# Loading the next image after the keys' round trip instead of before it, in a two-layer attention kernel

## The chip, the cores and the metric

The kernel runs on one core of a Trainium2 chip. The metric is device time in microseconds of one execution. Five things work side by side and meet at semaphores: TensorE (PE), VectorE (DVE), ScalarE (ACT), GpSimd (POOL, unused here) and SyncE (SP), which only issues DMAs. Each has one instruction stream that it follows strictly in order: an instruction that waits holds up everything written behind it on the same engine.

## The reference

Eight images `x` of 256 channels by 32x32 pixels go through two attention layers. Layer 0 normalizes over channels, makes queries, keys and values for 8 heads of 32, adds a position bias (from a small MLP) to the scores, takes the softmax, applies it to the values, projects and adds the input. Layer 1 is an attention with one head on the result.

```python
xn = (x - mean) / jnp.sqrt(var + EPS) * gamma        # over channels
q, k, v = split(einsum('oc,bcn->bon', w_qkv, xf))    # 8 heads of 32
sim = einsum('bhdi,bhdj->bhij', q, k) * scale + bias[None]
out = einsum('bhij,bhdj->bhdi', softmax(sim), v)
x = einsum('oc,bcn->bon', w_out, out) + residual
...
f, g, hh = Wf x + bf, Wg x + bg, Wh x + bh           # layer 1
attn = softmax(einsum('bno,bom->bnm', f, g), axis=2)
return gamma * einsum('bci,bij->bcj', hh, attn) + x
```

## The kernel before, in words

The images are a loop over `b` = 0 to 7. The 8 heads are two groups, `g` = 0 and 1, of four. Each group of each image has two phases. The rows phase has 32 slots (`m` = 0 to 31), each with one row tile: a 128x1024 block of scores made by two matmuls (L617, L618), to which DVE adds the bias and takes the maximum (L1037), and which ACT turns into a sum of exponentials (L836). The columns phase has 32 steps of two matmuls (L638), a bias addition (L1051), an exponential (L853), and after every second step four pairs of products with the values (L665).

Everything else is laid between these tiles by the tables at L191 to L216: an entry `(slot, kind, argument)` puts a piece of work behind the tile of that slot on the engine that has it. PE makes the row tile of slot `m` first and then the pieces of slot `m`. Work for the next image `b+1` runs inside image `b`. The entries that matter here, all in the rows phase of group 0:

- `q` at slots 3 to 6 and `k` at 11 to 14: the projections of group 1. `high_k` (ACT, 14) and `low_k` (DVE, 16) split the keys into two parts in the tile `st`.
- `proj` at 14 to 21: layer 0's output projection of the image before, absent in image 0.
- `mean` at 20 to 23: four pieces of the channel mean of image `b+1`, read from `xn`. Its first piece waits for the load of `xn`. It stands on PE behind row tile 20 and `proj` 6.
- `centre` at 23 (DVE, L903), `square` at 24 (ACT, L724), `var` at 27 to 30 (PE, reads `st`), then `rstd` and `norm`.

Row tiles alternate between two places in PSUM, so PE can be two row tiles ahead of DVE.

Queries and keys take a round trip through HBM to be laid out by head. `q_out` and `k_out` (L335) store `st`, 1 MiB; `q_in` (L348, six DMAs of 256 KB) and `k_in` (L362, three DMAs of 512 KB) wait for that store and read it into 32 partitions at a time of `q_stack` and `k_stack`. All DMAs are issued by SP, in the order of `element` at L400, and go through one queue. `k_out` for group 1 waits for `low_k` of slot 16, and `k_in` waits for that store. The load of the next image, 1 MiB into `xn` (L407), waits until the last readers of the old `xn` (`v` at slots 4 to 11 and `k` at 11 to 14) are done.

Of the kernel before, what the change touches and what calls it, by code (L numbers as in the profile page):

```python
# [25 lines left out]
def two_layer_attention(nc, x, gamma, w_qkv, w_out, w0, b0, w1, b1, w2, b2,  # L26
# [24 lines left out]
    with ExitStack() as ctx:  # L51
# [131 lines left out]
        def need(eng, name, b, n):  # L183
            value = b * per_batch[name] + n
            if value > 0:
                eng.wait_ge(SEMS[name], value)
# [110 lines left out]
        def split(g, t, half=NHALF - 1):  # L297


            return (1 - t) * NHALF + half + 1 if g == 0 else 2 * NHALF + t + 1  # L300
# [4 lines left out]
        def _(sp):  # L305
# [28 lines left out]
            def through_dram(dram, store_sem):  # L334
                sp.dma_start(dram.ap().rearrange("l h d n -> (h d) l n"), st[:].bitcast(F32)).then_inc(store_sem, 16)  # L335

            def q_out(b, g):
                need(sp, "lo_ready", b, split(g, 0))
                need(sp, "q_loaded", b, g * Q_DMAS)
                through_dram(q_dram, q_stored)  # L340

            def q_in(b, g, done):

                need(sp, "q_stored", b, 16 * (g + 1))
                need(sp, *done)
                for r, part in enumerate((0, 0, 1)):
                    for half in range(NHALF):
                        sp.dma_start(q_stack[r * HD:(r + 1) * HD, g, half].bitcast(F32),  # L348
                                     q_dram.ap()[part, :, :, half * HALF:(half + 1) * HALF]
                                     .rearrange("h d n -> d h n")).then_inc(q_loaded, 16)  # L350

            def k_out(b, g):
                need(sp, "lo_ready", b, split(g, 1))
                need(sp, "k_loaded", b, g * K_DMAS)
                through_dram(k_dram, k_stored)

            def k_in(b, g):

                need(sp, "k_stored", b, 16 * (g + 1))
                need(sp, "s_mm", b - 1, (g + 1) * SN)  # L360
                for r, part in enumerate((0, 1, 0)):
                    sp.dma_start(k_stack[r * HD:(r + 1) * HD, g].bitcast(F32),  # L362
                                 k_dram.ap()[part].rearrange("h d n -> d h n")).then_inc(k_loaded, 16)

            def shift_to_stack(b, g, r):

                need(sp, "rows_ready", b, g * NHALF + r + 1)
                for part in range(2):
                    sp.dma_start(q_stack[KS + part:KS + part + 1, g, NHALF - 1 - r].bitcast(F32)
                                 .rearrange("p h (t n) -> p (h t) n", n=P),  # L370
                                 shift_rows[part * HM:(part + 1) * HM, r, :].bitcast(F32)).then_inc(rows_loaded, 16)

            def residual_in(b):
                need(sp, "y_stored", b, 0)
                sp.dma_start(x1[:], x_dram[b]).then_inc(res_loaded, 16)

            def result_out(b):
                need(sp, "y_ready", b, KC * NHALF)
                sp.dma_start(out_dram[b], x1[:]).then_inc(y_stored, 16)
# [20 lines left out]
            def element(b, first, last):  # L400
                q_out(b, 1)
                q_in(b, 1, ("s_mm", b, 0))
                if not last:

                    need(sp, "v_mm", b, NT)
                    need(sp, "qk_mm", b, split(1, 1))
                    sp.dma_start(xn[:], x_dram[b + 1]).then_inc(x_loaded, 16)  # L407
                k_out(b, 1)
                k_in(b, 1)
                for r in range(NHALF):  # L410
                    shift_to_stack(b, 0, r)
                if not last:
                    k_out(b + 1, 0)
                    k_in(b + 1, 0)
                for r in range(NHALF):
                    shift_to_stack(b, 1, r)
                if not first:
                    result_out(b - 1)
                if not last:
                    q_out(b + 1, 0)  # L420
                    q_in(b + 1, 0, ("s_mm", b, SN))
                residual_in(b)

            batches(element)
            result_out(B - 1)
            sp.wait_ge(y_stored, 16 * B)
# [689 lines left out]
```

## Time and profile before

| | us |
|---|---|
| Median of 3 runs | 1826.01 |
| Lowest and highest | 1825.38, 1826.04 |
| The profiled execution, its own time | 1826.01 |
| Its span in the trace | 1824.2 |

The mean granted clock of TensorE in the profiled execution is 0.928 of full speed. PE is busy for 89% of the span, DVE for 82%, ACT for 76%. In the trace the lines of one engine can be read as a list in order of time: start, duration, instruction, and in brackets how long the engine sat idle before it and on what. Of a DMA the profile tells when SP issued it and how long it took from there to landing.

### The profile page before, as it was taken

Reading aid. Unit: us, or ns where it says so; the run is one execution under the profiler, and the core shown is the slowest. Engines: PE = TensorE matmul, PEld = TensorE weight load, DVE = VectorE, ACT = ScalarE, POOL = GpSimd, SP = SyncE. Lnnn points to the kernel's source line nnn. Section 1 sums busy time; section 2 is a strip of 40 time slices with the busy share of each in tenths; the row PEclk is TensorE's granted clock in tenths of the full one; section 3 lists DMA queues with packets and bytes.
Section 4 is the critical chain, followed back from the end, with each engine's and each line's share of the span. In section 5 each row is a group of like instructions: output and inputs, shape, how many; then the busy total and the mean of one; then the engine's idle time right before and its main releaser. Section 6 shows DMA issues by size and latency. Waiting matters only on the chain.

```text
span 1824.2 us, 18855 instructions
## 1 busy us (share of the span) xinstructions
PE 1617.4 (89%) x6033; PEld 762.3 (42%) x6033; DVE 1498.5 (82%) x2217; ACT 1387.4 (76%) x2043; POOL 0.2 (0%) x4
## 2 busy tenths in 40 slices
PE   6635889989998999989998999989998999989988
PEld 2123333535444453534444353534444353535424
DVE  4226889889898989889898989889898988889853
ACT  1215888888788888878888787878788787889753
POOL 0000000000000000000000000000000000000000
PEclk8657878999999999999999999999999999989999
DMA  1298022502034102502034102502034111500000
GB/s 59 57 207 211 1 59 70 151 1 58 16 113 116 51 9 83 159 3 58 4 125 116 47 13 74 158 12 59 1 111 133 36 23 63 144 15 1 26 22 23
DMA packets 59031, 122.48 MB, mean 67 GB/s; under 512 B 22507, under 2 KB 25131, under 8 KB 58923
## 3 DMA queue, kind: packets, MB, share of 16 engines
q1 hardware_dynamic: 58932, 121.28, 24.3%
q8 instruction: 48, 0.79, 0.2%
q14 instruction: 51, 0.41, 0.1%
HBM read 78.66 MB, written 44.13 MB: 67 GB/s over the span
## 4 chain that ended last, share of the span: by engine, by line
PE 51%; DVE 24%; issue 17%; DMA 3%; ACT 3%; SPq 2%; DVEq 0%; ACTq 0%
DVE biased L1037 13%; PE psum L563 9%; PE psum L638 9%; PE psum L665 8%; PE psum L617 6%; PE psum L443 5%; DVE biased L1051 5%; PE psum L618 4%; PE psum L486 3%; PE psum L520 2%; PE psum L496 1%; SPq L387 1%; DMA q_parts<-st 1%; ACT probs L853 1%; DVE probs L971 1%
## 5 line engine op out<-in xcount | busy, mean ns | idle before, releaser
L1037 DVE CUSTOM_DVE_ANT_0 biased<-psum,bias_lines_sb 128x1024 f32<-128x1024 f32 x512 | 617.0, 1222 | 161.4 <-PE psum L618 125.0
L836 ACT ACTIVATE biased<-biased,nmax 128x1024 f32<-128x1024 f32 x512 | 587.2, 1147 | 144.0 <-DVE nmax L1037 139.9
L1051 DVE TENSOR_TENSOR biased<-psum,bias_lines_sb 128x1024 f32<-128x1024 f32 x512 | 598.4, 1218 | 43.5 <-PE psum L638 32.5
L853 ACT ACTIVATE probs<-biased 128x1024 f32<-128x1024 f32 x512 | 536.5, 1056 | 127.1 <-DVE biased L1051 107.5
L638 PE MATMUL psum<-q_stack,k_stack 98*128 98x512 f32 x1024 | 393.6, 492 | 38.8 <-DVE nmax L1037 16.2
L617 PE MATMUL psum<-k_stack,q_stack 96*128 96x512 f32 x512 | 331.3, 647 | 89.5 <-DVE nmax L1037 48.4
L638 PEld LDWEIGHTS psum<-q_stack,k_stack 98*128 98x128 f32 x1024 | 179.2, 201 | 326.8 <-issue 152.8
L665 PE MATMUL psum<-probs,vT 128*32 128x512 f32 x2048 | 283.0, 622 | 6.1 <-DVE st L926 3.9
L617 PEld LDWEIGHTS psum<-k_stack,q_stack 96*128 96x128 f32 x512 | 100.2, 196 | 274.0 <-DVE nmax L1037 175.2
L618 PE MATMUL psum<-k_stack,q_stack 96*128 96x512 f32 x512 | 212.1, 414 | 0.0
L563 PE MATMUL psum<-probs 128*128 128x512 f32 x384 | 186.6, 592 | 0.0
L618 PEld LDWEIGHTS psum<-k_stack,q_stack 96*128 96x128 f32 x512 | 102.7, 201 | 50.6 <-issue 47.3
L486 PE MATMUL psum<-xn,wqkvT 128*128 128x512 f32 x128 | 77.3, 698 | 26.3 <-DVE st L920 15.3
L836 ACT ACTIVATION_READ_ACCUMULATOR biased<-biased,nmax 128x1 f32 x512 | 96.1, 188 | 0.0
L563 PEld LDWEIGHTS psum<-probs 128*128 128x128 f32 x384 | 72.6, 189 | 46.4 <-issue 36.1
L665 PEld LDWEIGHTS psum<-probs,vT 128*32 128x32 f32 x2048 | 42.4, 109 | 101.3 <-issue 74.4
L784 ACT ACTIVATE probs<-probs,nmax 128x1024 f32<-128x1024 f32 x48 | 54.9, 1144 | 16.4 <-DVE probs L983 15.6
L443 PE MATMUL psum<-xn,wqkvT 128*128 128x512 f32 x128 | 66.8, 603 | 0.0
L496 PE MATMUL psum<-wqkvT,xn 128*128 128x256 f32 x256 | 65.7, 378 | 0.0
L532 PE MATMUL psum<-whT,x 128*128 128x256 f32 x256 | 65.5, 380 | 0.0
L508 PE MATMUL psum<-o,woutT 128*128 128x512 f32 x128 | 64.4, 593 | 0.8 <-ACT o L805 0.8
L563 PE MATMUL psum<-o,probs 128*128 128x512 f32 x128 | 64.8, 592 | 0.0
(86 smaller groups left out, 1148.2 us busy)
## 6 DMA issues: line engine op xcount, KB each, us to landing
k_stack<-k_parts SPq DMA_DIRECT2D x48, 512.0 KB, 7.3
q_stack<-q_parts SPq DMA_DIRECT2D x96, 256.0 KB, 5.7
k_parts<-st SPq DMA_DIRECT2D x16, 1024.0 KB, 4.5
q_parts<-st SPq DMA_DIRECT2D x16, 1024.0 KB, 3.9
xn<-in_x_dram SPq DMA_DIRECT2D x8, 1024.0 KB, 8.2
x<-in_x_dram SPq DMA_DIRECT2D x8, 1024.0 KB, 9.1
out_dram<-x SPq DMA_DIRECT2D x8, 1024.0 KB, 4.1
bias_lines_sb<-bias_lines SPq DMA_DIRECT2D x32, 240.0 KB, 23.7
```

Of the source, the lines that this page charges most:

```text
L443: mm = pe.matmul(psum[0:rows, bank + half, :], lhsT(k), src[:, k, half * HALF:(half + 1) * HALF], start=(k == 0), stop=(k == KC - 1))
L486: mm = pe.matmul(psum[:, bank, :], wqkvT[:, k, t * C:t * C + P], xn[:, k, half * HALF:(half + 1) * HALF], start=(k == 0), stop=(k == KC - 1))
L496: mm = pe.matmul(psum[:, 4 + arg % 2, 0:C], xn[:, k, arg * P:(arg + 1) * P], wqkvT[:, k, 2 * C:3 * C], start=(k == 0), stop=(k == KC - 1))
L563: mm = pe.matmul(psum[:, 4 + 2 * c + half, :], hs[:, t % HS, c * P:(c + 1) * P], attn1[t % 3][:, half * HALF:(half + 1) * HALF], start=(t ...
L617: pe.matmul(psum[:, bank, :], lhsT, back(keys, 0, HALF, N), start=True, stop=True)
L618: pe.matmul(psum[:, bank + 1, :], lhsT, back(keys, HALF, HALF, N), start=True, stop=True).then_inc(SEMS["a_mm"], 1)
L638: mm = pe.matmul(psum[:, bank + i, :], k_stack[:, g, 2 * j + i, t * P:(t + 1) * P], q_stack[:, g, NHALF - 1 - half, 2 * j + i, ::-1], star ...
L665: mm = pe.matmul(psum[h * HD:(h + 1) * HD, 4 + half, :], vT[:, t, (g * HG + h) * HD:(g * HG + h + 1) * HD], probs[:, ((q - PV_LAG) * HP + ...
L836: nc.scalar.activation(biased[:, m % BIASED, :], biased[:, m % BIASED, :], ACT.Exp, scale=-1.0, bias=nmax[:, m:m + 1], accum_out=rowsum[:, ...
L853: nc.scalar.activation(probs[:, n % P_SLOTS], biased[:, n % BIASED, :] .rearrange("p (i n) -> p i n", i=2), ACT.Exp).then_inc(SEMS["probs_ ...
L1037: nc.vector.tensor_tensor_reduce(biased[:, m % BIASED, :], pair(bank_of(g, first, ("rows", m))), bias_lines[:, g * HG + h, a0:a0 + N], -1. ...
L1051: nc.vector.tensor_tensor(biased[:, n % BIASED, :].rearrange("p (i n) -> p i n", i=2), psum[:, bank:bank + 2, :], bias_lines[:, g * HG + 2 ...
```

## The change

In SP's order for an image, the load of the next image moves from before `k_out` and `k_in` of group 1 to behind them. Its two waits move with it. No other line changes, and nothing changes on the other engines.

```diff
             def element(b, first, last):
                 q_out(b, 1)
                 q_in(b, 1, ("s_mm", b, 0))
+                k_out(b, 1)
+                k_in(b, 1)
                 if not last:
 
                     need(sp, "v_mm", b, NT)
                     need(sp, "qk_mm", b, split(1, 1))
                     sp.dma_start(xn[:], x_dram[b + 1]).then_inc(x_loaded, 16)
-                k_out(b, 1)
-                k_in(b, 1)
                 for r in range(NHALF):
                     shift_to_stack(b, 0, r)
```

On SP, this is the place in image 0; the same move stands in each of images 1 to 6, seven in all (image 7 loads nothing). L335 is the store of the keys, L362 their reading back, L348 that of the queries, L369 the next DMAs on SP.

```order
 L348 DMA q_stack<-q_parts 32x4x512 [waits q_stored]
 L348 DMA q_stack<-q_parts 32x4x512 x5
-L407 DMA xn<-in_x_dram 128x2x1024 [waits qk_mm,v_mm]
 L335 DMA k_parts<-st 128x2x1024 [waits k_loaded,lo_ready]
 L362 DMA k_stack<-k_parts 32x4x1024 [waits k_stored]
 L362 DMA k_stack<-k_parts 32x4x1024 x2
+L409 DMA xn<-in_x_dram 128x2x1024 [waits qk_mm,v_mm]
 L369 DMA q_stack<-shift_rows 1x16x128 [waits rows_ready]
```

The load (now L409) stands behind two more waits of SP, `lo_ready` and `k_stored`, and behind four more DMAs.

## Rows read from the trace of the kernel before

**Rows 1.** The page, section 1: busy time of each engine.

```profile
PE 1617.4 (89%) x6033; PEld 762.3 (42%) x6033; DVE 1498.5 (82%) x2217; ACT 1387.4 (76%) x2043; POOL 0.2 (0%) x4
```

**Rows 2.** Timeline of SP's queue, images 1 and 2: start, duration, DMA.

```profile
349.92 0.38 SPq L335 DMA_DIRECT2D k_parts<-st  x1
...
547.09 2.69 SPq L348 DMA_DIRECT2D q_stack<-q_parts  x6
550.87 0.39 SPq L407 DMA_DIRECT2D xn<-in_x_dram  x1
556.40 0.38 SPq L335 DMA_DIRECT2D k_parts<-st  x1
561.36 1.27 SPq L362 DMA_DIRECT2D k_stack<-k_parts  x3
```

**Rows 3.** The page, section 6: KB each, median us from issue to landing.

```profile
xn<-in_x_dram SPq DMA_DIRECT2D x8, 1024.0 KB, 8.2
```

**Rows 4.** Line L443: weight loads of the mean, image 2, then images 1 to 6.

```profile
L443 PEld LDWEIGHTS psum<-xn,mean_w x8: 188/188/192, 560.3 to 566.2; 128*128 128x128 f32 x8
L443 PEld LDWEIGHTS psum<-xn,mean_w x48: 187/188/192, 353.8 to 1389.7; 128*128 128x128 f32 x48
```

**Rows 5.** Timeline of DVE in image 2: row tiles 21 and 24.

```profile
563.06 1.22 DVE L1037 CUSTOM_DVE_ANT_0 biased<-psum,bias_lines_sb 128x1024 f32<-128x1024 f32 x1
...
569.96 1.22 DVE L1037 CUSTOM_DVE_ANT_0 biased<-psum,bias_lines_sb 128x1024 f32<-128x1024 f32 x1
```

**Rows 6.** Windows in image 2: granted clock, DMA share and GB/s stand last.

```profile
core 0: us, PE busy (x) PEld busy (x) DVE busy (x) ACT busy (x) POOL busy (x), PEclk, DMA share, GB/s
548.50:556.00 7.50, 7.50 (x24) 4.17 (x23) 6.36 (x12) 6.60 (x10) 0.00 (x0) 1.00 1.04 230
556.00:560.50 4.50, 3.75 (x11) 1.67 (x10) 4.36 (x13) 3.29 (x8) 0.00 (x0) 1.00 1.01 413
```

**Rows 7.** Timeline of SP's queue, image 7, which loads no next image.

```profile
1587.02 0.38 SPq L335 DMA_DIRECT2D k_parts<-st  x1
1590.92 1.25 SPq L362 DMA_DIRECT2D k_stack<-k_parts  x3
```

**Rows 8.** Windows in image 7, while the keys are read back.

```profile
1592.00:1599.20 7.20, 5.28 (x15) 2.52 (x16) 6.86 (x13) 5.87 (x10) 0.00 (x0) 0.92 1.00 212
```

**Rows 9.** Timeline of SP's queue, end of image 1: the residual's load behind `q_in`.

```profile
515.81 2.70 SPq L348 DMA_DIRECT2D q_stack<-q_parts  x6
518.55 0.43 SPq L375 DMA_DIRECT2D x<-in_x_dram  x1
```

**Rows 10.** Line L375 at 518.55: its time from issue to landing.

```profile
DMA to landing us min/median/max: 9.0/9.0/9.0
```

**Rows 11.** Timeline of SP's queue in image 0, same place as rows 2.

```profile
159.01 0.39 SPq L407 DMA_DIRECT2D xn<-in_x_dram  x1
159.50 0.41 SPq L335 DMA_DIRECT2D k_parts<-st  x1
170.62 1.27 SPq L362 DMA_DIRECT2D k_stack<-k_parts  x3
```

**Rows 12.** Timeline of PE in image 0, slot 20, the mean's first matmul.

```profile
168.24 1.22 PE L443 MATMUL psum<-xn,mean_w 128*128 128x512 f32 x1 [6.11 <-DMA xn<-in_x_dram]
```

**Rows 13.** Timeline of DVE in image 0: row tile 24.

```profile
179.59 1.22 DVE L1037 CUSTOM_DVE_ANT_0 biased<-psum,bias_lines_sb 128x1024 f32<-128x1024 f32 x1
```

**Rows 14.** Windows in image 0 after that wait, columns as in rows 6.

```profile
168.20:171.20 3.00, 2.96 (x5) 1.73 (x6) 0.00 (x0) 0.00 (x0) 0.00 (x0) 0.50 0.54 217
...
174.60:177.60 3.00, 2.86 (x9) 1.38 (x9) 2.65 (x5) 1.68 (x5) 0.00 (x0) 1.00 1.04 216
```

**Rows 15.** Timeline of PE in image 0: first row tile after the longest wait.

```profile
118.12 0.79 PE L617 MATMUL psum<-k_stack,q_stack 96*128 96x512 f32 x1 [23.70 <-DMA q_stack<-q_parts]
```

**Rows 16.** Windows after that wait, columns as in rows 6.

```profile
124.70:130.70 6.00, 5.96 (x10) 3.19 (x11) 4.39 (x7) 4.80 (x8) 0.00 (x0) 0.54 1.02 222
```

**Rows 17.** Timeline of PE, image 2: group 1's first row tile.

```profile
628.99 0.47 PE L617 MATMUL psum<-k_stack,q_stack 96*128 96x512 f32 x1 [0.68 <-DVE biased L1051]
```

## The prediction

> **What bounds the kernel now.** I read the page first: PE is busy for 89% of the span and DVE for 82% [rows 1], so in the middle of an image there is next to no idle time in which a new wait could hide. Then SP's queue, since only SP's order changes. In image 2 the load of the next image is issued at 550.87 and the store of the keys at 556.40; SP stood idle between them, waiting for the DVE piece `low_k` of slot 16 [rows 2]. So the load does not hold the store back at present, except in the DMA engines. Then the reader of the load: the mean's first weight load on PE starts at 560.3 [rows 4], while the load lands 8.1 to 8.3 us after its issue [rows 3], at about 559.0. PE did not wait; the load has 1.3 us in hand. Images 1 to 6 repeat this: in image 1 the mean starts 3.9 us after the store of the keys (353.8 against 349.92), in image 2 also 3.9 us (560.3 against 556.40) [rows 2, 4].
>
> Last, the DMA windows, for what the queue does. While `q_in` is read back the 16 engines are fully busy at only 230 GB/s; right after it they move 413 GB/s for 4.5 us, which is the image's load and then the store, 1 MiB each [rows 6]. The load thus went in its turn, behind what had been issued before it, and took some 2.5 us of engine time.
>
> **The change, step by step.** Nothing is removed or added. One DMA of 1 MiB per image, seven in all, moves behind one store, three reads and two waits of SP.
>
> *Issue.* The store stays at 556.40, as it waits for `low_k`. With no load ahead of it in the DMA engines it should land as in image 7, which has none: `k_in` is issued 3.90 us after the store (1590.92 less 1587.02) [rows 7], instead of 4.96 us (561.36 less 556.40) [rows 2]. So `k_in` starts at 560.30, and with its three DMAs at 1.27 us SP reaches the load at 561.6. That is already past the 560.3 at which PE wants the data.
>
> *Landing.* The load now stands behind 1.5 MiB of `k_in`. In image 7 these reads keep the engines full from 1.1 us to 8.3 us after their issue, at 212 GB/s (1592.0 to 1599.2) [rows 7, 8]. From 560.30 that ends at 568.6. The load's own 1 MiB takes 2.5 us at 413 GB/s [rows 6], to 571.1, and landing follows 0.5 to 0.9 us behind the last byte. A second way to the same number: the residual's load, issued right behind the 1.5 MiB of `q_in`, lands at 518.55 + 9.0 = 527.6, which is 11.7 us after `q_in` began to be issued at 515.81 [rows 9, 10]; from 560.30 that gives 572.0. I take 571.7, between 571.3 and 572.3.
>
> *The new wait.* PE stands at the mean's first piece from 560.3 to 571.7: 11.4 us. Behind it in PE's order are the last `proj` pieces, row tile 21 and all later ones. DVE and ACT can finish tiles 19 and 20, which PE has already made, and then have nothing. Tile 21 starts on DVE at 563.06, back to back with the tile before [rows 5], so there is no slack there to eat the wait. In image 0 the store of the keys is issued at 159.50 right behind the load, and the load is late even now: PE waits 6.11 us for it, to 168.24 [rows 11, 12]. There the load and the store exchange places in the queue, so the store lands at about 168.2 and the load another 11.4 us later, 179.6. PE's restart moves from 168.2 to 179.6: 11.4 us again. Seven times 11.4 is 79.8 us.
>
> *The clock.* Image 0 shows what follows such a wait. After it the granted clock is 0.50 (the level of 1.2 GHz) at 168.2 to 171.2, and 1.00 (2.4 GHz) again at 174.6 [rows 14]. From the mean's start to DVE's tile 24 it takes 179.59 less 168.24 = 11.35 us in image 0 [rows 12, 13], and 569.96 less 560.3 = 9.66 us in image 2, whose clock is full [rows 4 to 6]. The difference is 1.7 us, though image 0 has two matmuls of `proj` less in that stretch; I add 0.6 us for those at half clock: 2.3 us for each of images 1 to 6, 13.8 us. Image 0 has this cost already. The bounds for an image are 0 (full clock, PE refills its lead of two tiles) and 5 us (the clock still at half for 6 us at 124.7 to 130.7, after the longest wait of 23.7 us) [rows 15, 16]. I take the nearer case, the wait of 6.11 us on the same instruction.
>
> The Trainium skill, TensorE: Matmul & The Clock Gate, Part 1, says of such a ramp that it is under 1% of a typical kernel's span and not worth fitting. By that the sum would leave out the clock's term and be 1905.8 us. The trace agrees with the size for one wait, 2.3 us, but there would be six of them.
>
> *What could be gained.* `k_in` is read back 1.06 us sooner in images 1 to 6 and some 2.4 us sooner in image 0. Its first reader is group 1's first row tile, at 628.99 in image 2, released by DVE and not by a DMA [rows 17], and some 59 us after the reads end. I cost it at nothing; the row loops of group 0 hide it.
>
> *Sum.* 79.8 + 13.8 = 93.6 us on the profiled execution's own 1826.01, which is also the median of the runs shown: 1919.6. I say 1919.
>
> **The rivals.**
>
> *A: the wait is shorter, because the load does not queue behind all of `k_in`.* Either the 16 engines take the load in between, or `k_in` runs faster alone than I think. If the load shared the engines evenly with `k_in` it would need 5 us instead of 2.5 from 562.5 on, land near 568.2, and PE would wait 7.9 us. For it: three reads in flight leave some room in the queue, as busy engines at 212 GB/s are not at the 413 of the store. Against: the step from 230 to 413 GB/s at 556 is sharp [rows 6], and the residual's load behind `q_in` took 9.0 us [rows 10]. Time: 7 x 7.9 + 13.8 = 69.1, so 1895.
>
> The Trainium skill, DMA: Bandwidth & Descriptors, Anatomy of one DMA, fits a DMA from the gpsimd queue as 2.0 us plus bytes at 436 GB/s. If `k_in` followed that rule, its 1.5 MiB would pass in 3.6 us and the load would land about 8 us after 560.30, for a wait of 8.0 us: the same 1895 or so as rival A. The trace speaks against it with 212 GB/s for these reads.
>
> *B: the clock costs more.* With 11.4 us of standing instead of 6.11, and a half-rate stretch like the one of 124.7 to 130.7, the longer ramp costs 5 us for each of six images, or further dips follow in `var` behind it. For it: the wait is nearly twice that of image 0. Against: in image 0 the clock was at half all through its wait as well, so it can't fall lower. Time: 79.8 + 30, so 1936.
>
> *C: not slower.* The mechanism would be the cover of PE's stand: the load's place at slot 20 would be late by less than its 1.3 us plus PE's lead of two row tiles, about 3.9 us together, and `k_in`'s 1.06 us would be worth something. For it: only that SP's queue gets the keys out sooner. Against: SP can't issue before 561.6, and no load in this trace landed in under 8.0 us. It decides if the load lands by 564. Its price would be 6 x 1.06 + 2.4 = 8.8 us of gain at best: 1817.
>
> *D: the wait is there, but half of it is given back*, because DVE works off its backlog of two tiles meanwhile (2 x 1.22 us in each image) and PE later outruns it. Against: PE at half clock is the slower of the two after the restart, and DVE starts tile 21 today without idling. Time: 93.6 less 17, so 1902.
>
> **How the numbers follow.** The forecast has 0.70, A 0.11, B 0.09, D 0.07, C 0.03. The forecast's own bounds are 7 x 0.5 us for the landing and 6 x 1.5 us for the clock: 1907 to 1932. To hold 8 in 10 I reach to A and most of the way to B: 1894 to 1936. A measurement of this kernel tells about 0.2% from no change, 3.7 us. All cases but C are slower by far more, so slower has 0.97; C is faster or the same, 0.015 each.
>
> **What would show it.** In the changed profile SP issues `k_in` 3.9 us after the store and the load 1.3 us after that, ahead of the shift DMAs; the load lands about 10 us after its issue. The waits list PE on the DMA of `xn` seven times, 11 us each in images 1 to 6 and about 17.5 us in image 0, some 85 us in all, and nothing on `k_stack`. The granted clock drops to half in slot 20 of every image. The forecast is wrong if the load lands before 568 in image 2, if PE's wait there is under 9 us, or if the spacing of the images (206 us now between stores of the keys) grows by less than 10 or more than 17 us.

## The result and the profile after

The changed kernel takes 1922.42 us (median of 4 runs, 1921.68 to 1923.93) against 1825.7 us for the kernel before (median of 4). The ratio is 1.0532, with a 95% interval of 1.0513 to 1.055: 97 us slower. The forecast was 1919, in a range of 1894 to 1936.

Where the 97 us are can be read from the store of group 1's keys (L335), which SP issues once per image, in slot 16 of group 0's rows phase. The spans of the two traces are 1921.2 and 1824.2 us.

| stretch between stores of the keys | before | after | more |
|---|---|---|---|
| start to image 0 | 159.50 | 158.18 | -1.3 |
| image 0 to image 1 | 190.42 | 202.91 | 12.5 |
| image 1 to image 7, six images | 1237.10 | 1323.05 | 86.0 |
| image 7 to the end | 237.2 | 237.1 | -0.1 |

So each of images 1 to 6 takes 14.3 us more, and hardly anything is given back anywhere. The waits say what that is. Who waited, for what, us in total, times, longest:

```profile
PEld psum L443 <- DMA xn<-in_x_dram: 94.5, 7, 19.1
PE psum L443 <- DMA xn<-in_x_dram: 88.8, 7, 18.4
```

Before, the same two lines had one wait each, in image 0 [rows 12]:

```profile
PEld psum L443 <- DMA xn<-in_x_dram: 6.8, 1, 6.8
PE psum L443 <- DMA xn<-in_x_dram: 6.1, 1, 6.1
```

PE now waits at the mean's first piece in all seven images: 19.1 us in image 0 and (94.5 - 19.1) / 6 = 12.6 us in the others, counted at the weight load. The busy times hardly move (before: [rows 1]):

```profile
PE 1631.9 (85%) x6033; PEld 767.3 (40%) x6033; DVE 1499.9 (78%) x2217; ACT 1388.3 (72%) x2043; POOL 0.2 (0%) x4
```

With the same 6033 instructions PE is busy for 14.5 us longer; DVE adds 1.4 us and ACT 0.9.

The chain of work that ended last, in image 2 (start, us, what), shows the path that the load now stands on:

```profile
579.85 1.15 DVE st L916
581.01 3.88 DMA k_parts<-st
584.91 0.30 SPq L362
...
586.26 11.00 DMA xn<-in_x_dram
597.26 0.04 issue
597.30 2.07 PE psum L443 x2
```

The steps are `low_k` on DVE, the store, the issue of the reads, the load, and then the mean. The load lands 11.0 us after its issue [rows 3: 8.2], and its issue is 5.25 us after the store's, where it used to be 5.5 us ahead of it. In the queue's timeline (answering [rows 2]):

```profile
581.01 0.38 SPq L335 DMA_DIRECT2D k_parts<-st  x1
584.91 1.25 SPq L362 DMA_DIRECT2D k_stack<-k_parts  x3
586.26 0.39 SPq L409 DMA_DIRECT2D xn<-in_x_dram  x1
```

PE in slots 20 to 22 of the same image, idle time before in brackets:

```profile
584.49 1.02 PE L508 MATMUL psum<-o,woutT 128*128 128x512 f32 x2
597.30 2.07 PE L443 MATMUL psum<-xn,mean_w 128*128 128x512 f32 x2 [11.79 <-DMA xn<-in_x_dram]
598.39 1.42 PE L617 MATMUL psum<-k_stack,q_stack 96*128 96x512 f32 x1
...
600.03 1.91 PE L508 MATMUL psum<-o,woutT 128*128 128x512 f32 x2
601.73 1.21 PE L443 MATMUL psum<-xn,mean_w 128*128 128x512 f32 x2
```

A pair of matmuls of this size took 1.02 us before the wait (L508). Behind it a pair takes 2.07 us (L443) and 1.91 us (L508). DVE, tiles 21 and 24 (answering [rows 5]):

```profile
600.38 1.23 DVE L1037 CUSTOM_DVE_ANT_0 biased<-psum,bias_lines_sb 128x1024 f32<-128x1024 f32 x1 [12.63 <-PE psum L618]
...
608.83 1.22 DVE L1037 CUSTOM_DVE_ANT_0 biased<-psum,bias_lines_sb 128x1024 f32<-128x1024 f32 x1
```

Tile 21, which used to follow its forerunner at once, comes after 12.63 us of idling. And the windows of that stretch, with granted clock, DMA share and GB/s last (answering [rows 6, 8, 14]):

```profile
585.50:594.10 8.60, 0.01 (x1) 0.00 (x0) 2.25 (x5) 2.48 (x4) 0.00 (x0) 0.67 0.98 205
594.10:596.50 2.40, 0.00 (x0) 0.00 (x0) 0.00 (x0) 0.00 (x0) 0.00 (x0) 0.50 0.89 357
...
599.40:600.40 1.00, 1.00 (x3) 0.77 (x3) 0.02 (x1) 0.00 (x0) 0.00 (x0) 0.50 0.00 0
600.40:602.40 2.00, 2.00 (x4) 0.67 (x2) 1.64 (x3) 0.00 (x0) 0.00 (x0) 0.58 0.00 0
602.40:604.40 2.00, 2.00 (x9) 1.00 (x7) 0.58 (x2) 1.09 (x2) 0.00 (x0) 1.00 0.00 0
```

First the slow reads of `k_in` at 205 GB/s, then the rest of the load at 357; the clock falls while PE stands and is back at about 602.2, 5 us after the restart.

### The profile page after: what moved, and what is told of

Same layout as the page of the kernel before. It is cut to its first block, busy times and chain, and to the rows that moved or that the text cites. A ratio compares the mean times of both kernels' runs of the same rounds, so it can differ in the third digit from the quotient of the medians.

```text
span 1921.2 us, 18855 instructions
## 1 busy us (share of the span) xinstructions
PE 1631.9 (85%) x6033; PEld 767.3 (40%) x6033; DVE 1499.9 (78%) x2217; ACT 1388.3 (72%) x2043; POOL 0.2 (0%) x4
## 4 chain that ended last, share of the span: by engine, by line
PE 48%; DVE 22%; issue 16%; DMA 8%; ACT 3%; SPq 3%; DVEq 0%; ACTq 0%
DVE biased L1037 12%; PE psum L563 9%; PE psum L638 8%; PE psum L665 7%; PE psum L443 6%; PE psum L617 5%; DVE biased L1051 5%; DMA xn<-in_x_dram 4%; PE psum L618 4%; PE psum L486 3%; DMA k_parts<-st 2%; PE psum L520 1%; PE psum L496 1%; SPq L387 1%; PE psum L508 1%
## 5 line engine op out<-in xcount | busy, mean ns | idle before, releaser
L617 PE MATMUL psum<-k_stack,q_stack 96*128 96x512 f32 x512 | 336.3, 657 | 88.0 <-DVE nmax L1037 47.6
L618 PE MATMUL psum<-k_stack,q_stack 96*128 96x512 f32 x512 | 213.9, 418 | 0.0
L443 PE MATMUL psum<-xn,mean_w 128*128 128x512 f32 x64 | 44.1, 786 | 88.8 <-DMA xn<-in_x_dram 88.8
L779 ACT CAST shift_rows<-psum 32x128 fp32r<-32x128 f32 x32 | 7.9, 245 | 107.0 <-PE psum L602 107.0
L508 PE MATMUL psum<-o,woutT 128*128 128x512 f32 x128 | 68.6, 627 | 0.8 <-ACT o L805 0.8
L443 PE MATMUL psum<-xn,wqkvT 128*128 128x512 f32 x128 | 66.3, 599 | 0.0
```

Of the source, the lines that this page charges most:

```text
L443: mm = pe.matmul(psum[0:rows, bank + half, :], lhsT(k), src[:, k, half * HALF:(half + 1) * HALF], start=(k == 0), stop=(k == KC - 1))
L508: mm = pe.matmul(psum[:, 4 + j % 2, :], woutT[:, gg, c * P:(c + 1) * P], o[:, gg, half * HALF:(half + 1) * HALF], start=(gg == 0), stop=(g ...
L617: pe.matmul(psum[:, bank, :], lhsT, back(keys, 0, HALF, N), start=True, stop=True)
L618: pe.matmul(psum[:, bank + 1, :], lhsT, back(keys, HALF, HALF, N), start=True, stop=True).then_inc(SEMS["a_mm"], 1)
```

## The experiments

The theory is that PE's wait is the load's landing, which is set by what lies ahead of it in the one DMA queue and by when SP reaches it; each wait then costs some half-rate clock. The rivals are that only SP's waits matter, or only the queue, that the clock costs nothing, and that other images give something back.

**e1_between.** The load goes between the store and the reads. The cut is against the changed kernel.

```diff
                 k_out(b, 1)
-                k_in(b, 1)
                 if not last:
                     ...
                     sp.dma_start(xn[:], x_dram[b + 1]).then_inc(x_loaded, 16)
+                k_in(b, 1)
```

> The load of the next image stands between the store of the keys and their reading back. My theory (PE's wait is the load's place in the DMA queue): the load is issued 0.4 us after the store, its 1 MiB follows the store's 2.5 us, it lands 6.7 us after the store was issued, and PE waits 2.8 us in images 1 to 6, of which its lead over DVE hides 1 us; image 0 loses 2.5 us. Sum about 14 us: 1839 us, or 1852 if each short wait also costs the clock 2 us. Rival one (the cost in the changed kernel is the reading back alone, the store ahead is free): 1826. Rival two (any load behind the store is as late as in the changed kernel): 1922.

Measured: 1859.49 us, ratio 1.0187 (1.0172 to 1.0202). Of the 97 us, 63 are gone once the reads, and SP's wait for the store, stand behind the load instead of ahead of it. But it is 7 us over my higher figure. The load lands 7.4 us after its issue (median), not 6.3, and PE waits (35.3 - 9.9) / 6 = 4.2 us per image:

```profile
PEld psum L443 <- DMA xn<-in_x_dram: 35.3, 7, 9.9
```

An image takes 5.1 us more than before. PE's lead of two tiles hides none of it, and the clock falls at this short wait as well: in image 2 PE idles 3.39 us, and the window at the restart has a granted clock of 0.50:

```profile
569.20:572.00 2.80, 2.77 (x5) 1.54 (x6) 0.00 (x0) 0.15 (x2) 0.00 (x0) 0.50 1.04 208
```

So both rivals fall, and a size of mine too.

**e2_wait_only.** The load stays ahead of the store, as in the kernel before, but SP waits first for what the store waits for. The cut is against the kernel before.

```diff
                     need(sp, "v_mm", b, NT)
                     need(sp, "qk_mm", b, split(1, 1))
+                    need(sp, "lo_ready", b, split(1, 1))
                     sp.dma_start(xn[:], x_dram[b + 1]).then_inc(x_loaded, 16)
                 k_out(b, 1)
                 k_in(b, 1)
```

> The load stands ahead of the store of the keys, as in the kernel before, but SP first waits for the same semaphore as the store does. The load is then issued 5.5 us later than before, with an empty queue ahead of it. My theory (what lies in the queue sets the landing): it lands 4.0 us after its issue instead of 8.1, within 0.5 us of when PE wants it, and the time is 1826 to 1829 us. Rival (each us of later issue counts, whatever lies in the queue): 5.5 us less the 1.3 us in hand are 4.2 us for each of six images, so 1851 us.

Measured: 1842.4 us, ratio 1.0091 (1.0076 to 1.0107). Between the two. The load lands 6.5 us after its issue, sooner than the 8.2 behind the reads of the queries, but not in the 4.0 I had taken from the stores; PE waits 2.8 us per image and an image takes 3.5 us more.

```profile
DMA to landing us min/median/max: 6.3/6.5/8.9
```

**e8_store_later** was made for that miss: as e2_wait_only, with one more wait ahead of the store.

```diff
                     sp.dma_start(xn[:], x_dram[b + 1]).then_inc(x_loaded, 16)
+                    need(sp, "x_loaded", b + 1, 16)
                 k_out(b, 1)
```

> As e2_wait_only, but SP lets the store of the keys wait until the load has landed, so nothing at all shares the DMA engines with the load. e2_wait_only took 6.5 us from issue to landing where 4.0 were expected, and PE waited 2.8 us per image. Theory (two causes: a load alone takes 4.9 us, as the last residual's load in the kernel before shows, and the store issued 0.5 us behind it takes engine time from it for the rest): it lands in 4.9 us, PE waits 1.2 us, and the time is about 1833 us. Rival (the store is innocent, a load of the next image takes 6.5 us from an idle queue): 1842 us, as e2_wait_only.

Measured: 1831.14 us, ratio 1.004 (1.0026 to 1.0054), and

```profile
DMA to landing us min/median/max: 4.8/4.9/9.2
```

Both causes hold. A load alone takes 4.9 us, and a store issued 0.5 us *behind* it makes it 6.5. PE waits (14.7 - 6.8) / 6 = 1.3 us per image. Between the stores of images 1 to 6 an image takes 1.35 us more (image 7 is left out, as its store has no load to wait for). The five differ among themselves, from 0.3 us less to 2.5 us more, so this is a rough figure; the medians of the runs are 7.0 us apart, 1.2 us for each of six images.

**e4_small_keys.** The changed kernel, with 1 MiB less in the reads ahead of the load. In images 1 to 7 it leaves out most of two of the three reads of the keys of group 1, so only its time means anything.

```diff
                 for r, part in enumerate((0, 1, 0)):
+                    cols = 16 if b and g and r else N
-                    sp.dma_start(k_stack[r * HD:(r + 1) * HD, g].bitcast(F32),
+                    sp.dma_start(k_stack[r * HD:(r + 1) * HD, g, :, 0:cols].bitcast(F32),
                     ...
```

> The changed kernel, but in images 1 to 7 the second and third reading back of the keys for group 1 fetch 16 of 1024 columns, so 0.5 MiB stands ahead of the load instead of 1.5 MiB, while SP's order and waits are the same; the keys of those images are left incomplete. My theory: the queue ahead is shorter by 1 MiB at about 200 GB/s, 5.2 us, and PE's wait in images 1 to 6 falls from 12.4 to about 7 us: 1922 less 31, about 1891 us. Rival (the wait is set by when SP reaches the load, after the store has landed): no change, 1922 us.

Measured: 1892.39 us, ratio 1.0366 (1.0351 to 1.0382), as forecast. In image 2 SP issues the load 5.25 us after the store, exactly as in the changed kernel:

```profile
578.62 0.38 SPq L335 DMA_DIRECT2D k_parts<-st  x1
582.52 1.25 SPq L363 DMA_DIRECT2D k_stack<-k_parts  x3
583.87 0.39 SPq L410 DMA_DIRECT2D xn<-in_x_dram  x1
```

yet the load lands in 6.0 us instead of 11.0 (medians of the seven), and PE's wait is (64.8 - 18.7) / 6 = 7.7 us instead of 12.6. That is 5 us for 1 MiB of reads: the bytes ahead count, not only the moment of issue. What is left, 7.7 us, is the later place together with the 0.5 MiB of reads still ahead of the load. By the 4.9 us of a load alone (e8_store_later) those take 1.1 us of the 6.0, so the place alone costs some 6.6 us, an estimate.

**e3_warm.** Constant matmuls ahead of PE's wait, in the changed kernel. PE's other wait at this place, for `lo_ready`, moves ahead of them. Here `b` is the image that the mean is made for, so the matmuls also run in image 0.

```diff
+                        need(pe, "lo_ready", b - 1, split(1, 1))
+                        for _ in range(24 if b else 0):
+                            pe.matmul(psum[0:P, 6, :], mean_w[:], wqkvT[:, 0, 0:HALF], start=True, stop=True)
                         need(pe, "x_loaded", b, 16)
-                        need(pe, "lo_ready", b - 1, split(1, 1))
```

> The changed kernel, with 24 matmuls of constants into an unused place of PSUM ahead of PE's wait for the load, so that PE works for some 10 us of its wait of 12 us. The wait itself stays. My theory (about 2 us of the 14.3 us that each of images 1 to 6 loses are matmuls at half clock after the wait): the granted clock stays at 1.00 behind the wait and the time falls by 10 to 13 us, to about 1911 us. Rival (these 2 us are PE and DVE refilling their lead, and the clock costs nothing): 1922 us.

Measured: 1963.89 us, ratio 1.076 (1.0742 to 1.0778). My filler was too long: each product is two matmuls in the trace, 48 in all, and the mean started when they ended, not when the load had landed.

```profile
596.83 20.76 PE L454 MATMUL psum<-wqkvT,mean_w 128*128 128x512 f32 x48
617.43 1.02 PE L443 MATMUL psum<-xn,mean_w 128*128 128x512 f32 x2
```

It tells nothing of the clock's price, so it was repeated at half the length.

**e7_warm_short.** `range(12 if b else 0)` in the same place.

> As e3_warm, but with 12 products instead of 24: the trace of e3_warm showed each as two matmuls, 20.8 us in all, longer than the wait they were to fill. Twelve take 10.4 us of the 12.4 us that PE waits in images 1 to 6, so the wait on the load stays and only the clock changes. Theory (about 1.9 us per image is half clock after the wait): 1922 less 11, about 1911 us. Rival (the clock costs nothing, the rest is the lead of PE over DVE being made up): 1922 us.

Measured: 1911.28 us, ratio 1.0469 (1.0455 to 1.0483).

```profile
586.37 10.46 PE L454 MATMUL psum<-wqkvT,mean_w 128*128 128x512 f32 x24
598.04 1.13 PE L443 MATMUL psum<-xn,mean_w 128*128 128x512 f32 x2 [1.22 <-DMA xn<-in_x_dram]
598.61 0.80 PE L619 MATMUL psum<-k_stack,q_stack 96*128 96x512 f32 x1
```

The load still releases the mean (1.22 us of idling, then 1.13 us for its pair instead of 2.07), and the windows behind it show a granted clock of 1.00:

```profile
597.00:600.00 3.00, 1.96 (x6) 1.15 (x7) 0.22 (x1) 0.00 (x0) 0.00 (x0) 1.00 0.01 4
```

An image takes 218.7 us instead of 220.5. Work without use made the kernel 11 us faster than the changed one: the clock's share of the loss is 1.8 us for each of six images. The 12.5 us that an image still takes more than before are the wait. In image 0, where the wait is longer, 7.1 us of idling are left behind these matmuls, and the mean's first pair takes 2.07 us again, so nothing is gained there.

**e6_image0.** The change in image 0 alone (`if b == 0:` ahead of the load, `if b > 0:` behind it).

> The change made in image 0 alone; images 1 to 6 keep the order of the kernel before. Theory (the waits simply add, one per image, and image 0 costs 11 to 12 us, all of it wait, since its clock was at half already): 1825 plus 11, 1836 us. Rival (later parts of image 0 or the images behind it give some of the wait back): under 1832 us.

Measured: 1837.53 us, ratio 1.0064 (1.0051 to 1.0077), 12.4 us more. The stores of images 0 and 1 are 202.9 us apart, as in the changed kernel, and the later images are at 205.5 to 207.2 us as before. So the loss of image 0 stands by itself and is not made up later.

**e5_early.** The kernel before, with the load moved the other way. The cut is against the kernel before.

```diff
                 q_out(b, 1)
-                q_in(b, 1, ("s_mm", b, 0))
                 if not last:
                     ...
                     sp.dma_start(xn[:], x_dram[b + 1]).then_inc(x_loaded, 16)
+                q_in(b, 1, ("s_mm", b, 0))
                 k_out(b, 1)
```

> The kernel before with the load moved the other way: behind the store of the queries but ahead of their reading back. It is issued at the same time as before (its own two waits end at slot 14), but no longer has the 1.5 MiB of reads of the queries ahead of it. From the runs so far a load into an idle queue lands 6.4 us after its issue. Theory (the load's place in the queue is what PE feels): in image 0 it lands before PE wants it at 162, so the wait of 6 us there goes, and images 1 to 6 stay as they are, since they did not wait: 1819 us. Rival (image 0 is held by other things as well, so the wait moves elsewhere, or the queries' reads come too late): 1825 us or more.

Measured: 1817.12 us, ratio 0.9956 (0.9944 to 0.9969), faster than the kernel before by 8.0 us. In image 0 SP issues the load at 147.96 instead of 159.01 [rows 11], since it no longer stands behind the reads, which have to wait for their store:

```profile
140.26 0.38 SPq L335 DMA_DIRECT2D q_parts<-st  x1
147.96 0.39 SPq L406 DMA_DIRECT2D xn<-in_x_dram  x1
155.35 2.71 SPq L348 DMA_DIRECT2D q_stack<-q_parts  x6
```

and PE starts the mean without a wait:

```profile
160.63 0.63 PE L618 MATMUL psum<-k_stack,q_stack 96*128 96x512 f32 x1
161.06 1.91 PE L443 MATMUL psum<-xn,mean_w 128*128 128x512 f32 x2
```

In my expectation I had put the issue at the same time as before; that was wrong for image 0. Images 1 to 6 keep their length (206.3 us on the mean, before 206.2). The two profiled spans are 6.8 us apart, and 5.8 us of that lie ahead of the store of the keys of image 1 (344.11 instead of 349.92).

**e9_lines_later.** e5_early, and half of the 32 loads of the bias lines behind the first shift DMAs of image 0.

```diff
-            for h in range(G * HG):
+            lines_in(0)
...
                 for r in range(NHALF):
                     shift_to_stack(b, 0, r)
+                    if first and r == 0:
+                        lines_in(1)
```

> e5_early, and the 16 loads of the bias lines for the heads of group 1 move from the start of the program to behind the first shift DMAs of image 0. In the kernel before all 32 stand in the queue ahead of the store of the queries of image 0, which lands 15.7 us after its issue, so that ScalarE waits 6.4 us for it and PE 7.8 us behind. Theory (the place in the queue sets this wait too): the store lands in about 4 us, the wait of PE goes, and the time is 1817 less 8, about 1809 us. Rival (something else holds image 0 then, or the later lines are missed at group 1): 1817 us or more.

Measured: 1812.51 us, ratio 0.9932 (0.992 to 0.9945), 12.4 us faster than the kernel before by that ratio, 8 of them from e5_early. Against e5_early the reads of the queries of image 0 are issued at 148.68 instead of 155.35, and the longest idle time of PE between slots 14 and 20 falls from 7.20 us to

```profile
153.51 0.72 PE L622 MATMUL psum<-k_stack,q_stack 96*128 96x512 f32 x1 [1.54 <-DVE nmax L1042]
```

The gain by the medians, 4.6 us over e5_early, is less than the 8 I had expected. The two profiled spans differ by 7.3 us (1817.4 and 1810.1), but the profiled execution of e5_early was the longest of its five, 2.1 us above their median, so the medians are the better measure.

## Why the prediction was right, and where it was off

*The issue* held to the tenth. `k_in` is issued 3.90 us after the store, the load 1.35 us later (forecast 1.3).

*The landing* was sized too small, and it is the term that missed by most. It was to be 11.4 us after `k_in` was issued (560.30 to 571.7); it is 12.35 us (584.91 to 597.26). The 16 engines are taken for 11.0 us by the reads and the load together (585.5 to 596.5), where the steps had 9.7. In the first 8.6 us they moved 1.76 MB at 205 GB/s. That is 0.19 MB more than the 1.57 MB of the reads, so a little of the load goes in between. The reads themselves are hardly later for it: their times from issue to landing are, in image 2 of the changed kernel and in image 7 of the kernel before, where no load stands behind them,

```profile
DMA to landing us min/median/max: 5.2/7.2/9.1
```

```profile
DMA to landing us min/median/max: 5.2/7.3/9.0
```

The slowest read is issued 0.9 us after the first, so the last of the reads lands 9.9 us after the issue of `k_in` even with nothing behind it. The prediction had ended them at 8.3 us, where the engines stop being full [rows 8]. How much of the miss comes from this, and what else makes the two together take longer, stays open. Between a load and a store, e8_store_later against e2_wait_only shows that what is issued behind takes engine time from what is ahead. The queue is in turn, but not strictly.

*The new wait* came on the same instruction in all seven images, 12.6 us instead of 11.4 in images 1 to 6. In image 0 the restart moved from 168.24 to 179.66, 11.4 us, as forecast, but by two misses that cancel:

```profile
167.17 1.25 SPq L362 DMA_DIRECT2D k_stack<-k_parts  x3
179.66 2.07 PE L443 MATMUL psum<-xn,mean_w 128*128 128x512 f32 x2 [18.36 <-DMA xn<-in_x_dram]
```

The store had landed by 167.17, where the prediction had 168.2, and the mean restarts 12.5 us behind that instead of 11.4. The step from image 0 to image 1 still cost 12.5 us, because the image began 1.3 us earlier up to the store. The waits had 79.8 us in the sum; measured, they are 6 x 12.6 = 75.6 and 11.4 for image 0, 87.0. Of each 12.6 us some 0.3 are no loss: counted from the store of the keys, the mean's first weight load starts 16.25 us after it on the mean of images 1 to 6, instead of 3.92, which is 12.3 us later. With the 1.9 us of the clock this is the 14.3 us of an image, near enough.

*The clock* was sized too large: 2.3 us for an image, of which 1.7 came from the rows and 0.6 was my addition. From the restart to tile 24 DVE takes 608.83 - 597.26 = 11.57 us against 9.66, 1.9 us, and e7_warm_short gives 1.8 us by taking the clock's fall away. The runs show 11.1 us for the whole term, the difference of e7_warm_short and the changed kernel, 0.6% of the time. The Trainium skill, TensorE: Matmul & The Clock Gate, Part 1, says of a kernel's first matmuls, before the full clock is granted, that the penalty is under 1% of a typical span; the prediction read this as leaving the term out. The 11.1 us are under that 1% too, and still a ninth of the loss.

The two misses have opposite signs, 7 us too little for the waits and 3 us too much for the clock, which is why 93.6 stands so near 97.0. That is luck: the number was better than its terms.

*Nothing gained* was right: no wait of PE for a load of `k_stack` appears in either trace. *Rival A* (a shorter wait, 1895) falls with the 11.0 us of landing, and e4_small_keys shows what it would have looked like. *Rival B* (the clock costs 5 us) falls with the 1.9 us. *Rival C* (not slower) falls with the waits. One of the arguments against it was wrong as it stood: a load did land in under 8.0 us in the trace of before, the residual's last one at 1731.58, in 4.9 us. *Rival D* (half given back) falls with the table of the stretches: 14.3 us per image is more than the wait, not less.

None of the prediction's three signs of being wrong came up.

Across the runs the length of an image in the middle of the kernel follows PE's wait for the load:

| kernel | load lands after issue, us | PE's wait per image | image longer by |
|---|---|---|---|
| before | 8.2 | 0 | 0 |
| e8_store_later | 4.9 | 1.3 | 1.35 |
| e2_wait_only | 6.5 | 2.8 | 3.5 |
| e1_between | 7.4 | 4.2 | 5.1 |
| e4_small_keys | 6.0 | 7.7 | 9.2 |
| after | 11.0 | 12.6 | 14.3 |

The row of e8_store_later is over five images, the others over six. There is no cover to be seen: even the shortest wait, 1.3 us, costs about its own length, and behind the longer ones the clock comes on top.

## What to carry to other kernels

Where one sequencer issues all DMAs in a written order, ask of each move what bytes now stand ahead of the moved transfer, and which waits of the sequencer; here 1 MiB of slow reads was worth 5 us per image, and the later place, with 0.5 MiB of reads still ahead, 7.7 us. A load whose reader is on a nearly full engine belongs ahead of the round trips that nobody waits for soon, and here one more step in that direction gained 8 us, most of it in image 0. Look at the first iteration by itself: it had the wait already, and so showed in the old trace what the change would do to all the others.

## What was unexpected of the hardware

- A load of 1 MiB from HBM into an idle queue took 4.9 us to land, a store of the same size 3.9 us.
- With a store issued 0.5 us behind it the same load took 6.5 us: here a DMA was slowed by one that came after it on the same queue.
- An idle time of PE of only 2.0 us (e2_wait_only, image 2) was followed by half clock: the window from 564.2 to 568.0 has a granted clock of 0.55. In the kernel before, which has no wait here, it was 1.00 around the mean (last line).

```profile
563.20:564.20 1.00, 0.94 (x3) 0.49 (x3) 0.31 (x2) 0.66 (x1) 0.00 (x0) 1.00 1.01 418
564.20:568.00 3.80, 3.80 (x7) 1.56 (x5) 1.92 (x3) 0.58 (x2) 0.00 (x0) 0.55 0.47 162
```

```profile
562.50:569.50 7.00, 6.95 (x22) 3.36 (x20) 6.57 (x11) 5.21 (x11) 0.00 (x0) 1.00 1.01 221
```
